# How many plane pairs VectorE decodes itself, from tile 96 of the looked-up weights on

**Profiler page.** How to read it: one execution, slowest core, us unless ns; L and a number is a source line. 1 busy time by engine, 2 the same in 40 slices (tenths; PEclk the granted TensorE clock), 3 DMA queues, 4 the chain that set the end, 5 groups by cost and what they waited for, 6 DMA issues and landing times.

```text
span 2086.8 us, 30831 instructions; the slowest of 8 cores (2084.4 to 2086.8 us)
## 1 busy us (share of the span) xinstructions
PE 2052.5 (98%) x10049; PEld 952.4 (46%) x10049; DVE 1801.6 (86%) x2237; ACT 1864.1 (89%) x1166; POOL 172.4 (8%) x289
## 2 busy tenths in 40 slices
PE   5999999999999999999999999999999999999998
PEld 2444444444444444444444444444444444444443
DVE  4668888898999888998988898899898989989897
ACT  5799999899999899998899889999898989888896
POOL 1200000000000000001000000000001012111111
PEclk9999999999999999999999999999999999999999
DMA  9992143333444433449343454545444668778763
GB/s 222 197 197 76 67 122 122 102 119 113 131 132 122 116 103 116 132 133 188 97 138 132 144 170 142 162 151 153 161 151 153 161 207 227 221 197 227 209 186 111
DMA packets 150527, 313.49 MB, mean 150 GB/s; under 512 B 76386, under 2 KB 76514, under 8 KB 146146
## 3 DMA queue, kind: packets, MB, share of 16 engines
q1 hardware_dynamic: 110770, 176.25, 27.3%
q0 software_dynamic: 39600, 135.28, 26.3%
HBM read 253.82 MB, written 74.97 MB: 158 GB/s over the span
## 4 chain that ended last, share of the span: by engine, by line
PE 90%; DVEq 3%; DVE 2%; ACT 2%; DMA 1%; issue 1%; ACTq 0%; POOL 0%; POOLq 0%
PE kvb L1015 24%; PE pp L531 13%; PE pp L513 13%; PE kvb L1043 7%; PE ps_o L513 6%; PE ps_o L531 6%; PE pp L1015 5%; PE pp L996 3%; PE pp L1043 3%; PE kvb L1029 2%; DVEq L406 2%; PE ps_o L996 2%; PE ps_o L1043 1%; DMA wk_bf<-wk 1%; ACT pln L368 1%; PE kvb L567 1%
## 5 line engine op out<-in xcount | busy, mean ns | idle before, releaser
L368 ACT ACTIVATE pln<-gi,bi 128x2048 uint16<-128x2048 bf16 x870 | 1689.3, 1996 | 150.9 <-DVE wdec L407 150.4
L407 DVE TENSOR_TENSOR wdec<-wdec,pln 128x2048 uint16<-128x2048 uint16 x903 | 1106.2, 1225 | 118.4 <-ACT pln L368 39.1
L1015 PE MATMUL kvb<-xown,wring 128*128 128x512 bf16 x2304 | 506.7, 379 | 0.0
L1015 PEld LDWEIGHTS kvb<-xown,wring 128*128 128x128 bf16 x2304 | 223.7, 98 | 262.5
L531 PE MATMUL pp<-wv_bf,xmid 128*128 128x512 bf16 x1024 | 231.5, 379 | 0.0
L513 PE MATMUL pp<-wk_bf,xmid 128*128 128x512 bf16 x1024 | 231.3, 379 | 0.0
L1043 PE MATMUL kvb<-w3r,hT 128*128 128x512 bf16 x820 | 201.0, 379 | 0.0
L337 POOL DMA_DIRECT2D gi<-gidx x110 | 69.4, 631 | 1542.1 <-ACT pln L368 1142.5
L531 PEld LDWEIGHTS pp<-wv_bf,xmid 128*128 128x128 bf16 x1024 | 100.3, 98 | 120.7
L513 PEld LDWEIGHTS pp<-wk_bf,xmid 128*128 128x128 bf16 x1024 | 96.9, 98 | 105.8
L1043 PEld LDWEIGHTS kvb<-w3r,hT 128*128 128x128 bf16 x820 | 80.2, 98 | 96.7
(11 more groups left out here) (120 smaller groups left out, 1621.5 us busy)
## 6 DMA issues: line engine op xcount, KB each, us to landing
gi<-gidx POOLq DMA_DIRECT2D x110, 512.0 KB, 4.3
wring<-wh SPq DMA_DIRECT2D x86, 512.0 KB, 3.8
wh<-wdec POOLq DMA_DIRECT2D x67, 512.0 KB, 3.9
xt<-xb SPq DMA_DIRECT2D x32, 1024.0 KB, 7.8
wh<-wdec SPq DMA_DIRECT2D x60, 512.0 KB, 3.7
w3r<-wh SPq DMA_DIRECT2D x41, 512.0 KB, 8.5
gi<-gidx SPq DMA_DIRECT2D x19, 512.0 KB, 7.7
wk_bf<-wk POOLq DMA_DIRECT2D x16, 512.0 KB, 31.3
```

What stands on the lines that cost most here:

```text
L368: scalar.activation(out[:], gi[k % 2][:].bitcast(BF16), AF.Abs, bias=bi8[:, p : p + 1], scale=rsc[p]).then_inc(s_pl, 1)
L407: vector.tensor_tensor(wdec[k % 2][:], wdec[k % 2][:], pln[(7 * k + m) % NS][:], ALU.min).then_inc(s_mn, 1)
L1015: i = tensor.matmul(bank[g % 6][:], wring[k % 3][:, dc * 128 : (dc + 1) * 128], xown[:, dc, h2 * 512 : (h2 + 1) * 512], start=(dc == 0), s ...
```

**Starting point.**

| what | value |
|---|---|
| time, median of 3 runs | 2090.08 us (2088.53 to 2090.8) |
| the profiled execution: its time, its span | 2089.45 us, 2086.8 us on core 7 |
| spans of the 8 cores | 2084.4 to 2086.8 us |
| PE, ACT, DVE busy over the span | 98%, 89%, 86% |
| PE, ACT, DVE busy from 1680 to 1980 us | 300.0, 259.2, 270.4 us |
| one plane on ScalarE (L368) | 1996 ns, x870 in all |
| one minimum on VectorE (L407) | 1225 ns, x903 |
| a pair on VectorE (L382, L385) | 753 and 813 ns |
| preparing an index tile on VectorE (L377) | 688 ns, x129 |
| waits of PE from 1500 us to the end | one, 2.8 us, for DVE wdec L407 |

**Reference program.**

```python
def _L0_ffn_ref(x, lut, gate_idx, up_idx, down_idx):
    def _ghost_linear(x, idx, lut):
        w = lut[idx]                       # 16 entries, weights 5504 x 2048
        return jnp.einsum('bsh,oh->bso', x, w)
    gate = _ghost_linear(x, gate_idx, lut)
    up = _ghost_linear(x, up_idx, lut)
    h = jax.nn.silu(gate) * up
    return _ghost_linear(h, down_idx, lut)

xn = _layernorm(x, axis=-1)
# Q, K: relu(proj(xn)) * decay, V: proj(xn), linear attention over 4096 rows
x = x + attn(xn, Wq, bq, Wk, bk, Wv, bv, Wo, bo) + _L0_ffn_ref(xn, lut, ...)
```

**Patch.** In tiles 96 to 128 VectorE makes 2 pairs in odd tiles and 1 in even ones, instead of 1 pair in every fourth tile and 2 in the others. Tiles 96, 98, 100, ..., 128 with 2 pairs become 1 (17 tiles), tiles 99, 103, ..., 127 with 1 pair become 2 (8 tiles). So VectorE makes 9 pairs fewer, ScalarE 9 planes more: `PL_ALL` goes from 891 to 900. `PL_D` and `PL_G[-1]` = 713 stay, since they count planes. The 13 planes of the last two tiles were 7 and 6 and are 6 and 7. Four tiles have 26 planes of ScalarE instead of 25.

```diff
@@ -52,7 +52,7 @@
     if k < 96:
         return 2 if k % 4 == 3 else 1
-    return 1 if k % 4 == 3 else 2
+    return 2 if k % 2 else 1
```

**After the run.** Change in run time: +0.78%.

| what | before | after |
|---|---|---|
| time, runs | 2088.5 to 2090.8 us (5 runs) | 2104.9 to 2107.5 us (3 runs) |
| ratio, 95% interval | | 1.0078 (1.0064 to 1.0093) |
| the profiled execution: time, span | 2089.45, 2086.8 us (core 7) | 2107.53, 2104.7 us (core 6) |
| waits of TensorE after 1500 us | 2.8 us | 8.8 + 7.3 us |
| waits of VectorE for the first sum of quarters 1, 2, 3 | none, 2.43, 0.93 us | 7.20, 5.23, 8.22 us |

The kernel is slower by 0.78%, some 16 us.

The account below looks back on a forecast made before the run. TensorE was taken to bound the kernel nearly everywhere, with the end set by the decode on VectorE and ScalarE. The last tile's delay of 12.5 to 17.5 us gave 2090 + 15 = 2105 us, range 2098 to 2111.

Parts of the forecast that it names:

- The end is set by the decode: Last quarter: TensorE's last four matmuls of the first sum start 2.78 us late, behind tile 128's last minimum.
- What the decode gains before the third gate is lost in waiting: Up to 843 planes: a quicker decode only waits for TensorE, as VectorE already did there for 0.93 us.
- 50 planes are left instead of 41: Behind the third gate: at 1.95 to 2.05 us a plane, the last tile is ready 12.5 to 17.5 us later.
- The matmuls behind the last tile follow unchanged: End of the kernel: these matmuls still take 16 us, and nothing of the 2.78 us wait comes back.
- Tile 126 also comes late: Last quarter: TensorE waits for tile 126 too, within the same 12.5 to 17.5 us delay.
- The strongest way to no loss: Decode throughout: gains 1.7 us in four tiles, unhindered by counts, ending TensorE's wait: 2087.5 us; within 0.2% had chance 0.08.

**Why the prediction was right.**

The prediction was 2105 us, slower; the runs gave 2104.9 to 2107.5 us.

The main cause: the places at which VectorE leaves the decode to add up a quarter's sums are counts of ScalarE's planes, 753, 798 and 843: its gates. The change made each tile need more planes of ScalarE on average and left the counts. So the same count fell a tile earlier: VectorE waited 8.2 us for TensorE at the third count, and when it was through with the adds, 7 planes on, it stood at tile 121.3 instead of 122.5, with 50 planes instead of 41 to go. The last tile was ready 16.1 us later. That this is it, and not ScalarE's extra work, two runs show from both sides. With the counts raised to 756, 804 and 852 and all the extra work kept, the kernel took 2087.7 and 2090.7 us; the kernel before took 2092.05 us beside it (median). With the third count lowered from 843 to 834 in the kernel before and no work added, it took 2114.8 to 2117.1 us.

Point by point:

- *The end is set by the decode, TensorE's last wait of 2.8 us shows it.* Right. The last minimum began 16.1 us later and the matmul behind it 16.1 us later.
- *What the decode gains before the third gate is lost in waiting.* Right: VectorE's waits at the three gates were 7.2, 5.2 and 8.2 us.
- *50 planes are left instead of 41, in 97.5 to 102.5 us instead of 85.* Right. From the last add of the third quarter (end 1983.2 us) to the end of the last plane (2085.0 us) it was 101.8 us, 2.04 us for a plane, and 86.2 us before. The whole is near the slow end of the estimate, though in steady state a plane took 1.96 us, at its fast end: 50 such planes would be 98 us. The other 3.8 us arose ahead of the steady part, 2.5 of them in one wait of VectorE for an index tile. All eight cores had such a wait there, of 0.6 to 3.2 us, and the prediction had no term for it.
- *The matmuls behind the last tile follow unchanged.* Wrong by 1.8 us. From the first of them to the last add it took 2101.55 - 2086.49 = 15.1 us, and 2083.68 - 2070.40 = 13.3 us before, because the first nine of them ran at half the clock. The prediction had no term for the clock; the width of its range covered it.
- *Tile 126 also comes late, inside the same delay.* Right as a sum: TensorE waited 8.8 us for tiles 125 and 126 and then only 7.3 us for the last. That tile 125 would be late too was not forecast.
- *The strongest way to no loss: the counts don't hold the decode back, and the quicker pace takes away TensorE's last wait, 2087.5 us.* This did not happen here, but with the counts raised it nearly did: TensorE's last wait was gone on six of eight cores, and the last minimum ended 3.4 us earlier than before in the median core. On the slowest core it did not pay, by waits for index tiles.

With the change in tiles 96 to 121 alone the kernel took 2105.8 to 2109.2 us, with it in tiles 122 to 128 alone 2088.0 to 2094.7 us. So the loss arises ahead of the third count, by what is left undone there, and not in the last tiles.

**What to carry to other kernels.**

When two engines share work and other work is fitted in at fixed counts of it, a change of the split changes what the counts mean: ask how many units lie behind the last gate, and count them again. An engine that gets to a fixed gate sooner has gained nothing; here VectorE waited 7, 5 and 8 us at the three gates, and 9 units of 2 us more stood behind the last. Even with the gates moved, one pair less for VectorE and one plane more for ScalarE in each four tiles brought the decode forward by only some 3 us in the median core; a gain in the kernel's time is not shown (two runs, 2087.7 and 2090.7 us, beside 2092.05). And look at more than the slowest core before you judge a split: here it was one of two, of eight, that were held up by index tiles.

**What the runs showed of the hardware.**

A wait of TensorE can cost more than its length. Granted clock of TensorE (PEclk) by stretch, in the changed kernel:

```profile
2055.00:2064.00 9.00, 5.08 (x15) 1.98 (x16) 7.48 (x8) 8.84 (x6) 2.40 (x4) 0.62 0.58 173
2064.00:2075.00 11.00, 7.59 (x37) 3.30 (x35) 10.23 (x11) 10.18 (x6) 0.65 (x1) 1.00 0.53 125
2084.00:2092.00 8.00, 5.51 (x18) 2.21 (x19) 3.06 (x4) 0.97 (x1) 0.00 (x0) 0.62 0.08 33
```

and of the kernel before:

```profile
2055.00:2064.00 9.00, 9.00 (x43) 4.05 (x42) 8.31 (x9) 8.84 (x5) 0.00 (x0) 1.00 0.12 42
2064.00:2075.00 11.00, 8.22 (x39) 3.61 (x38) 7.16 (x7) 4.41 (x3) 0.00 (x0) 1.00 0.07 26
```

The columns are the stretch, its length, the busy time and count of PE, PEld, DVE, ACT and POOL, and then PEclk, the DMA share and GB/s. Behind the waits of 5.4 and 7.3 us the mean fell to 0.62; behind those of 2.8 us (before) and 3.4 us (after, at 2071.30) it stayed at 1.00. The matmuls of the timeline behind the wait of 5.4 us show the level:

```profile
2058.92 0.59 PE L1043 MATMUL kvb<-w3r,hT 128*128 128x512 bf16 x1 [5.43 <-DMA w3r<-wh]
2059.30 1.06 PE L1043 MATMUL pp<-w3r,hT 128*128 128x512 bf16 x2
2060.15 0.63 PE L1043 MATMUL ps_o<-w3r,hT 128*128 128x512 bf16 x1
2060.57 2.34 PE L1043 MATMUL kvb<-w3r,hT 128*128 128x512 bf16 x5
2062.71 0.65 PE L1043 MATMUL pp<-w3r,hT 128*128 128x512 bf16 x2
```

The nine from 2058.92 to 2062.71 us came 0.42 us apart, 1.2 GHz, where at full clock, 2.4 GHz, the eight of a step take 1.73 us, 0.216 each. So this stretch cost 9 x 0.205 = 1.9 us on top of its wait, and the one at the end 1.8 us. The Trainium skill, page "TensorE: Matmul & The Clock Gate", says under "Wait — 56ns, not 53.3ns?" that 512-column matmuls start 426.7 ns apart while the array is cold and 215.7 ns once warm. The trace agrees, with 0.42 and 0.216 us.

The length of the wait alone does not tell. Of the same run of the changed kernel, core 0 behind a wait of 3.61 us, at full clock, and core 5 behind one of 3.01 us, at half:

```profile
2069.59 0.38 PE L1043 MATMUL kvb<-w3r,hT 128*128 128x512 bf16 x1 [3.61 <-DMA w3r<-wh]
2069.80 0.59 PE L1043 MATMUL pp<-w3r,hT 128*128 128x512 bf16 x2
```

```profile
2067.15 0.58 PE L1043 MATMUL kvb<-w3r,hT 128*128 128x512 bf16 x1 [3.01 <-DMA w3r<-wh]
2067.53 1.06 PE L1043 MATMUL pp<-w3r,hT 128*128 128x512 bf16 x2
```

Over the eight cores of that run, by the starts of the matmuls, a stretch at the lower clock behind such a wait cost 1.2 to 2.6 us.

The same holds for the kernel before with its third gate lowered from 843 to 834 planes. TensorE waited four times for tiles from memory and once for the last, 19.0 us in all and 16.2 more than before, yet the span was 2113.7 - 2086.8 = 26.9 us longer. By the starts of its matmuls, those behind the five waits took another 9.8 us at the lower clock.
